# A 32-pair graph-attention block on one core: f2 of 27 pairs reaches all partitions through device memory instead of wide transposes

## The chip, the cores and the metric

The kernel runs on one core of one Trainium2 chip. The metric is device microseconds of one launch. The kernel before has a median of 737.5 us over 3 runs (737.5 to 737.52).

## The reference, cut to what matters

```python
h = relu(layernorm(x))                        # x: [64, 128, 256]
Wh = einsum('bnf,hfo->bhno', h, W_heads)      # 4 heads of 256 columns
f1 = einsum('bhno,ho->bhn', Wh, a[:, :O])
f2 = einsum('bhno,ho->bhn', Wh, a[:, O:])
e = f1[:, :, :, None] + f2[:, :, None, :]
e = where(e > 0, e, 0.01 * e)
e = where(adj[None, None] > 0, e, -1e9)
attn = softmax(e, axis=-1)
h1 = elu(einsum('bhnm,bhmo->bhno', attn, Wh)) # heads side by side: 1024 columns
out = elu(the same attention, one head, weights W_out, on h1)
y = relu(out @ w1 + b1) @ w2 + b2 + out
return x + layernorm(y) * gamma + beta
```

The score of row n and column m is f1[n] + f2[m]. f1 is a number per row, thus per partition. f2 runs along the columns and has to stand on all 128 partitions.

## The kernel before

The 64 graphs are worked as 32 pairs p of two graphs b = 0, 1. Every fp32 product is split into three products of a high and a low part. One pair passes these stages, each a function of the pair:

- SP (`load_x`, `load_residual`, `store`): loads x twice (for the layernorm, and for the residual) and stores the result, 256 KB each.
- VectorE (DVE) `statistics1`, `aggregate1`, `normalize1`; TensorE (PE) `transpose_h` (4 transposes of 128x128 into `wh_ps`); ScalarE (ACT) `h_hi` and DVE `h_lo` split it.
- PE `project(p, b, g)`: six products of 344 columns. The 1032 columns are the 1024 of Wh, four of f1 and four of f2. ACT `copy_projection` (the first by DVE `copy_first_projection`) brings them to `wh`.
- PE `spread_f2(p, b)`: four transposes of 128x128, one for each head, whose input is the one column f2 of that head repeated 128 times. They put f2 on all partitions of the PSUM bank `sc_ps[:, b]`. DVE `mask_f2` adds the mask and takes the row maximum, ACT `leaky_scores` adds f1.
- DVE `negate_shift`, ACT `softmax_exp`, DVE `invert_sums`, GpSimd (POOL) `normalize_prob`; PE `transpose_prob` into the same bank `sc_ps[:, b]`, ACT `copy_probT`; PE `attend` (8 products) into `at_ps`; ACT `elu_exp`, DVE `clip_exp`, `elu`; ACT `hc_hi_part`, DVE `hc_lo_part`.
- PE `project_out` (24 products), then the second attention with `spread_g`, `leaky_scores2`, `softmax_exp2`, `transpose_prob2`, `attend2`; ACT `elu_exp2`, DVE `elu2` (writes `o2`); PE `transpose_o`; ACT `oT_hi_part`, DVE `oT_lo_part`; PE `feed_forward1`, ACT `ff_relu`, DVE `ff_lo_part`, PE `feed_forward2`; DVE and POOL finish the second layernorm and DVE `add_up` writes `out_sb`.

Each engine works through a list of such calls that is written out in the code: `opening()`, then `period(i)` for i = 5 to 28, then `closing()`. The index i of a period is a label of that engine's list alone. Every instruction waits in order on its own engine, and semaphores tie the engines together. The lists set the order of everything. `fill_start` and `fill_end` are products on constants at places of the opening and closing.

Of the kernel before, what the change touches and what calls it, by code (L numbers as in the profile page):

```python
# [44 lines left out]
def gat_block(nc, x, adj, W_heads, a_heads, W_out, a_out, w1, b1, w2, b2, gamma, beta, out):  # L45
    B, N, F = x.shape
    H, _, O = W_heads.shape
    P = 128
# [13 lines left out]

    with ExitStack() as ctx:
# [43 lines left out]
        wh = sb("wh", [3, 2, WC])  # L107
        masked = sb("masked", [2, H, N + 1])
# [105 lines left out]
        f2_spread = sem("f2_spread")  # L214
        masked_set = sem("masked_set")
# [83 lines left out]
        def _(sp):  # L299
# [20 lines left out]

            def store(p):
                sp.wait_ge(out_set, count(1, p, 1))
                sp.dma_start(out_pairs[p], out_sb[:, :, :]).then_inc(stored, 16)

            def opening():
                load_x(1)
                load_residual(1)
                load_x(2)
                load_x(3)
                load_x(4)  # L330
                load_x(5)
                load_x(7)
                load_residual(0)
                load_x(6)
                store(0)
                store(1)

            def period(i):
                load_residual(i - 3)
                load_x(i + 3)  # L340
                store(i - 3)

            def closing():
                load_residual(PAIRS - 5)
                load_residual(PAIRS - 6)
                load_residual(PAIRS - 4)
                store(PAIRS - 6)
                store(PAIRS - 5)
                load_residual(PAIRS - 3)
                load_residual(PAIRS - 2)  # L350
# [11 lines left out]
        def _(pe):  # L362
# [55 lines left out]

            def spread_g(p):
# [131 lines left out]
            def opening():  # L551
                spread_a_out()
                fill_start(0)
                project(0, 0, 0)
                project(0, 0, 1)
                project(0, 0, 2)
# [62 lines left out]
                project(4, 0, 2)
                spread_f2(3, 1)  # L620
                feed_forward2(0)
                transpose_prob(3, 0)
                transpose_prob2(1)
                attend(2, 1)
                attend2(1)
                project(4, 1, 0)
                project(4, 1, 1)
                project(4, 1, 2)
                project_out(2, 0)
                attend(3, 0)  # L630
                spread_f2(4, 0)
                transpose_o(1)
                transpose_h(5)
                project_out(2, 1)
                feed_forward1(1)
                spread_g(2)
                project(5, 0, 0)
                project(5, 0, 1)
                project(5, 0, 2)
                transpose_prob(3, 1)  # L640
                feed_forward2(1)
                transpose_prob2(2)
                project(5, 1, 0)
                project(5, 1, 1)
                spread_f2(4, 1)
                attend(3, 1)
                project(5, 1, 2)
                attend2(2)
                transpose_prob(4, 0)
                project_out(3, 0)  # L650
                transpose_o(2)
                transpose_h(6)
                attend(4, 0)
                feed_forward1(2)
                project_out(3, 1)
                transpose_prob(4, 1)
                spread_f2(5, 0)
                spread_g(3)
                feed_forward2(2)
                attend(4, 1)  # L660
                spread_f2(5, 1)
                project(6, 0, 0)
                project(6, 0, 1)
                transpose_prob2(3)
                project(6, 0, 2)
                attend2(3)
                project_out(4, 0)
                project(6, 1, 0)
                project(6, 1, 1)
                transpose_prob(5, 0)  # L670
                project(6, 1, 2)
                transpose_h(7)
                transpose_o(3)
                attend(5, 0)
                feed_forward1(3)

            def period(i):
                project_out(i - 1, 1)
                spread_f2(i + 1, 0)
                transpose_prob(i, 1)  # L680
                spread_g(i - 1)
                feed_forward2(i - 2)
                project(i + 2, 0, 0)
                project(i + 2, 0, 1)
                spread_f2(i + 1, 1)
                attend(i, 1)
                project(i + 2, 0, 2)
                transpose_prob2(i - 1)
                project(i + 2, 1, 0)
                attend2(i - 1)  # L690
                project_out(i, 0)
                project(i + 2, 1, 1)
                transpose_prob(i + 1, 0)
                transpose_o(i - 1)
                project(i + 2, 1, 2)
                transpose_h(i + 3)
                attend(i + 1, 0)
                feed_forward1(i - 1)

            def closing():  # L700
                spread_f2(PAIRS - 2, 0)
                transpose_prob(PAIRS - 3, 1)
# [1107 lines left out]
```

## Time and profile before

| | |
|---|---|
| median of the runs | 737.5 us |
| the profiled execution's own time | 738.19 us |
| its span, first to last instruction | 736.3 us |
| PE busy | 722.6 us (98%) |
| ACT busy | 581.6 us (79%) |
| DVE busy | 565.8 us (77%) |
| POOL busy | 225.3 us (31%) |
| moved by DMA | 29.34 MB |

A matmul's duration in the trace contains the time in which it overlaps with the one before it, so the number of matmuls times their mean is more than the time they take. In the chain that ended last every piece begins where the one before it ends; there the pace can be read.

### The profile page before, as it was taken

The numbers are of one execution on the slowest core, as the hardware profiler recorded it, in microseconds if no ns is written. First come the engines' busy times: TensorE is split into PE (matmuls) and PEld (weight loads), VectorE is DVE, ScalarE is ACT, GpSimd is POOL, SyncE is SP. The second block draws the span as 40 slices with busy tenths as digits, with TensorE's granted clock in tenths as the row PEclk, the third lists the DMA queues.
The fourth block names the chain that finished last, engine by engine and source line by source line (L and its number), as shares of the span: only waits on it lengthen the run. The fifth ranks groups of instructions, "written<-read, shape, count | busy, mean of one in ns | idle before, by whom it ended". The sixth has DMA issues, their size and how long they took to land.

```text
span 736.3 us, 16940 instructions
## 1 busy us (share of the span) xinstructions
PE 722.6 (98%) x5604; PEld 708.3 (96%) x5604; DVE 565.8 (77%) x1797; ACT 581.6 (79%) x1671; POOL 225.3 (31%) x274
## 2 busy tenths in 40 slices
PE   9999999999999999999999999999999999999984
PEld 5999999999999999999999999999999999999974
DVE  6786788777788777787877778877778787677775
ACT  3788778887887888888888888788888888889751
POOL 4322332233322133332123332213333212322323
PEclk9999999999999999999999999999999999999999
DMA  7100111101111101111110111110111110100011
GB/s 225 30 16 2 44 59 32 34 24 43 45 44 44 31 16 44 44 45 44 40 31 20 44 45 44 45 31 15 45 44 45 44 40 31 34 2 16 29 44 43
DMA packets 29722, 29.34 MB, mean 40 GB/s; under 512 B 1986, under 2 KB 29634, under 8 KB 29635
## 3 DMA queue, kind: packets, MB, share of 16 engines
q1 hardware_dynamic: 29088, 27.73, 12.5%
q8 instruction: 45, 0.74, 0.4%
q10 hardware_dynamic: 548, 0.53, 0.2%
q14 instruction: 41, 0.34, 0.1%
HBM read 19.87 MB, written 8.39 MB: 38 GB/s over the span
## 4 chain that ended last, share of the span: by engine, by line
PE 97%; DVE 1%; issue 1%; ACT 1%; POOL 0%; POOLq 0%; DVEq 0%; ACTq 0%
PE at_ps L444 16%; PE wh_ps L367 8%; PE wh_ps L368 8%; PE wh_ps L372 8%; PE mix_ps L367 8%; PE mix_ps L368 8%; PE mix_ps L372 8%; PE ffn_ps L367 4%; PE ffn_ps L368 4%; PE ffn_ps L372 4%; PE ffn_ps L478 4%; PE sc_ps L415 4%; PE sc_ps L433 4%; PE wh_ps L382 2%; PE ffn_ps L487 2%; PE ffn_ps L525 1%
## 5 line engine op out<-in xcount | busy, mean ns | idle before, releaser
L1669 POOL TENSOR_TENSOR prob<-prob,pinv 128x512 f32<-128x512 f32 x64 | 70.7, 1104 | 247.9 <-DVE pinv L1182 247.9
L367 PE MATMUL mix_ps<-wo_hi,hc_hi 128*128 128x258 f32 x512 | 131.4, 294 | 0.6 <-ACT probT L846 0.6
L367 PE MATMUL wh_ps<-wh_hi,hT_hi 128*128 128x344 f32 x384 | 130.9, 343 | 0.0
L368 PE MATMUL mix_ps<-wo_lo,hc_hi 128*128 128x258 f32 x512 | 125.3, 282 | 0.0
L444 PE MATMUL at_ps<-probT,wh 128*128 128x128 f32 x1024 | 124.8, 275 | 0.0
L368 PE MATMUL wh_ps<-wh_lo,hT_hi 128*128 128x344 f32 x384 | 122.9, 322 | 0.0
L444 PEld LDWEIGHTS at_ps<-probT,wh 128*128 128x128 f32 x1024 | 119.6, 192 | 0.0
L816 ACT ACTIVATE prob<-score,nshift 128x128 f32<-128x128 f32 x256 | 99.7, 396 | 0.5 <-DVE nshift L1178 0.5
L367 PEld LDWEIGHTS mix_ps<-wo_hi,hc_hi 128*128 128x128 f32 x512 | 96.9, 189 | 1.5 <-issue 0.8
L368 PEld LDWEIGHTS mix_ps<-wo_lo,hc_hi 128*128 128x128 f32 x512 | 96.9, 189 | 0.8
L372 PE MATMUL wh_ps<-wh_hi,hT_lo 128*128 128x344 f32 x384 | 92.4, 321 | 0.0
L852 ACT ACTIVATE e<-at_ps 128x1024 f32<-128x1024 f32 x64 | 65.3, 1021 | 29.7 <-PE at_ps L444 29.7
L802 ACT COPY wh<-wh_ps 128x344 f32<-128x344 f32 x160 | 70.7, 444 | 16.3 <-PE wh_ps L372 16.2
L807 ACT ACTIVATE score<-masked,wh 128x129 f32<-128x129 f32 x256 | 82.2, 400 | 0.7 <-DVE masked L1170 0.7
L1200 DVE TENSOR_TENSOR hc_lo<-y,hc_hi 128x1024 fp32r<-128x1024 f32 x64 | 77.7, 1214 | 1.7 <-ACT hc_hi L858 1.7
L1194 DVE TENSOR_TENSOR y<-at_ps,e 128x1024 f32<-128x1024 f32 x64 | 77.9, 1217 | 0.2
L1661 POOL TENSOR_TENSOR veps<-mv,eps_row 128x2 f32<-128x2 f32 x64 | 14.2, 221 | 202.7 <-DVE mv L1300 180.3
L1263 DVE TENSOR_TENSOR oT_lo<-ffn_ps,oT_hi 128x512 fp32r<-128x512 f32 x32 | 22.1, 691 | 67.6 <-ACT oT_hi L877 67.4
L368 PEld LDWEIGHTS wh_ps<-wh_lo,hT_hi 128*128 128x128 f32 x384 | 73.4, 191 | 0.0
L367 PEld LDWEIGHTS wh_ps<-wh_hi,hT_hi 128*128 128x128 f32 x384 | 73.3, 191 | 0.0
L372 PE MATMUL mix_ps<-wo_hi,hc_lo 128*128 128x258 f32 x512 | 71.6, 283 | 0.0
L858 ACT CAST hc_hi<-y 128x1024 fp32r<-128x1024 f32 x64 | 66.8, 1044 | 2.8 <-DVE y L1194 2.6
(102 smaller groups left out, 1712.6 us busy)
## 6 DMA issues: line engine op xcount, KB each, us to landing
x_sb<-in_x SPq DMA_DIRECT2D x32, 256.0 KB, 2.8
xr<-in_x SPq DMA_DIRECT2D x32, 256.0 KB, 2.9
out<-out_sb SPq DMA_DIRECT2D x32, 256.0 KB, 2.2
wo_raw<-in_L_gnn_W_out SPq DMA_DIRECT2D x1, 1024.0 KB, 8.1
wh_raw<-in_L_gnn_W_heads SPq DMA_DIRECT2D x2, 256.0 KB, 4.7
wh_raw<-in_L_gnn_W_heads ACTq DMA_DIRECT2D x2, 256.0 KB, 5.3
w_raw<-in_L_gnn_w SPq DMA_DIRECT2D x2, 256.0 KB, 7.7
b_b<-in_L_gnn_b SPq DMA_DIRECT2D x1, 128.0 KB, 6.7
```

The lines of the kernel that those rows point to most:

```text
L367: pe.matmul(dst, w_hi[c], m_hi[c], start=(c == 0), stop=False)
L368: pe.matmul(dst, w_hi[c], m_lo[c], start=False, stop=False)
L372: last = pe.matmul(dst, w_lo[c], m_hi[c], start=False, stop=(c == n - 1))
L444: last = pe.matmul(at_v[:, c * N:(c + 1) * N], wh[:, p % 3, b, c * P:(c + 1) * P], probT[:, b, c // 2, :], start=True, stop=True)
L802: act.copy(wh[:, p % 3, b, g * GW:(g + 1) * GW], wh_ps[:, (3 * b + g) % 2, 0:GW]).then_inc(wh_set, 1)
L807: last = act.activation(score[:, b, h, :], masked[:, b, h, :], ACT.Prelu, bias=wh[:, p % 3, b, F1 + h:F1 + h + 1], alpha=ALPHA)
L816: last = act.activation(prob[:, b, h, :], score[:, b, h, 0:N], ACT.Exp, bias=nshift[:, b, h:h + 1], accum_out=psum_row[:, b, h:h + 1])
L852: act.activation(e1[:, b, :], at_v, ACT.Exp).then_inc(e1_set, 1)
L858: act.copy(hc_hi[:, b, :, :].rearrange("p c n -> p (c n)"), y1[:, b, :]).then_inc(hc_hi_set, 1)
L1194: dve.tensor_tensor(y1[:, b, :], at_v, e1[:, b, :], ALU.max).then_inc(y1_set, 1)
L1200: dve.tensor_tensor(hc_lo[:, b, :, :].rearrange("p c n -> p (c n)"), y1[:, b, :], hc_hi[:, b, :, :].rearrange("p c n -> p (c n)").bitcast( ...
L1669: pool.tensor_tensor(prob[:, b, :, :], prob[:, b, :, :], pinv[:, b, :].rearrange("p (h m) -> p h m", m=1).to_broadcast([P, H, N]), ALU.mul ...
```

## The change

For pairs 3 to 29 (27 pairs, `hops(p)`) the eight wide transposes of `spread_f2` are gone. In their place stands a way in six steps: DVE `gather_f2` copies the eight columns f2 of both graphs into `f2_cols` [128, 8]; PE `rows_f2` turns them with one transpose into eight rows of 128 in the corner `f2_t` of the bank `sc_ps[:, 1]`; ACT `copy_f2_rows` brings these to SBUF; ACT `put_f2` issues a DMA of 4 KB to device memory; SP `fetch_f2(p, b)` issues, for each graph, a DMA that reads four rows (2 KB) to each of the 128 partitions (256 KB); DVE `mask_f2` reads `f2_bc` in SBUF instead of the PSUM bank. Pairs 0, 1, 2, 30 and 31 keep `spread_f2`, and g keeps `spread_g`. The lists of all five engines are ordered anew, the opening and closing too; the number of fills is the same.

```diff
+    f2_dram = nc.dram_tensor("f2_dram", [2 * H, N], F32, kind="Internal").ap()
+    HOP_FIRST, HOP_END = 3, PAIRS - 2
...
+        f2_cols = sb("f2_cols", [2, H])
+        f2_rows = sb("f2_rows", [N])
+        f2_bc = sb("f2_bc", [2, H, N])
...
+        f2_t = sc_ps[0:2 * H, 1, 0:N]
...
+        def hops(p):
+
+            return HOP_FIRST <= p < HOP_END
+
+        def hopped(p):
+
+            return min(max(p - HOP_FIRST, 0), HOP_END - HOP_FIRST)
...
+            def fetch_f2(p, b):
+                sp.wait_ge(f2_stored, count(16, hopped(p), 16))
+                if hopped(p) > 0:
+                    sp.wait_ge(masked_set, count(2, p - 1, b + 1))
+                sp.dma_start(f2_bc[:, b, :, :].rearrange("p h n -> p (h n)"),
+                             f2_dram[b * H:(b + 1) * H, :].rearrange("(u h) n -> u (h n)", u=1).to_broadcast([P, H * N])).then_inc(f2_in[b], 16)
...
             def period(i):
-                load_residual(i - 3)
-                load_x(i + 3)
-                store(i - 3)
+                fetch_f2(i - 1, 0)
+                fetch_f2(i - 1, 1)
+                load_x(i + 2)
+                load_residual(i - 2)
+                store(i - 4)
...
+            def rows_f2(p):
+
+                pe.wait_ge(f2_cols_set, count(1, hopped(p), 1))
+                if later(p, 2):
+                    pe.wait_ge(probT_set, count(2, p - 2, 2))
+                if later(p, 1) and not hops(p - 1):
+                    pe.wait_ge(masked_set, count(2, p - 1, 2))
+                pe.transpose(f2_t, f2_cols[:, :, :].rearrange("p b h -> p (b h)"), ident[:, :]).then_inc(f2_rows_done, 1)
...
+                if hops(p) and later(p, 1):
+                    pe.wait_ge(probT_set, count(2, p - 1, b + 1))
+                if b == 1 and hops(p + 1):
+                    pe.wait_ge(f2_rows_set, count(1, hopped(p + 1), 1))
...
             def period(i):
+                feed_forward1(i - 5)
+                project_out(i - 4, 1)
+                project(i - 1, 0, 2)
+                spread_g(i - 4)
+                feed_forward2(i - 5)
+                project(i - 1, 1, 0)
+                transpose_prob(i - 3, 1)
+                project(i - 1, 1, 1)
+                project(i - 1, 1, 2)
+                transpose_prob2(i - 4)
+                attend(i - 3, 1)
+                transpose_h(i)
+                rows_f2(i - 1)
+                attend2(i - 4)
+                project_out(i - 3, 0)
+                transpose_prob(i - 2, 0)
+                transpose_o(i - 4)
+                project(i, 0, 0)
+                project(i, 0, 1)
+                attend(i - 2, 0)
...
+            def copy_f2_rows(p):
+                act.wait_ge(f2_rows_done, count(1, hopped(p), 1))
+                if hopped(p) > 0:
+                    act.wait_ge(f2_stored, count(16, hopped(p), 0))
+                act.copy(f2_rows[0:2 * H, :], f2_t).then_inc(f2_rows_set, 1)
+
+            def put_f2(p):
+                if hopped(p) > 0:
+                    for b in range(2):
+                        act.wait_ge(f2_in[b], count(16, hopped(p), 0))
+                act.wait_ge(f2_rows_set, count(1, hopped(p), 1))
+                act.dma_start(f2_dram, f2_rows[0:2 * H, :]).then_inc(f2_stored, 16)
...
             def period(i):
+                copy_projection(i, 1, 0)
+                softmax_exp2(i - 3)
+                copy_probT(i - 2, 1)
+                hc_hi_part(i - 2, 0)
+                copy_projection(i, 1, 1)
+                copy_projection(i, 1, 2)
+                copy_probT2(i - 3)
+                softmax_exp(i - 1, 0)
+                copy_f2_rows(i)
+                put_f2(i)
+                h_hi(i + 1)
+                elu_exp2(i - 3)
+                elu_exp(i - 2, 1)
+                leaky_scores(i - 1, 1)
+                copy_probT(i - 1, 0)
+                oT_hi_part(i - 3)
+                copy_projection2(i - 2, 0)
+                hc_hi_part(i - 2, 1)
+                softmax_exp(i - 1, 1)
+                copy_projection(i + 1, 0, 1)
+                elu_exp(i - 1, 0)
+                ff_relu(i - 3)
+                copy_projection2(i - 2, 1)
                 copy_projection(i + 1, 0, 2)
+                leaky_scores(i, 0)
+                leaky_scores2(i - 2)
...
+            def gather_f2(p):
+                dve.wait_ge(wh_set, count(5, p, 5))
+                if hopped(p) > 0:
+                    dve.wait_ge(f2_rows_done, count(1, hopped(p), 0))
+                dve.tensor_copy(f2_cols[:, :, :], wh[:, p % 3, :, F2:F2 + H]).then_inc(f2_cols_set, 1)
...
-                dve.wait_ge(f2_spread, count(2, p, b + 1))
+                if hops(p):
+                    dve.wait_ge(f2_in[b], count(16, hopped(p), 16))
+                else:
+                    dve.wait_ge(f2_spread, count(2, p - hopped(p), b + 1))
...
-                    last = dve.tensor_tensor_reduce(masked[:, b, h, 0:N], sc_ps[:, b, h * N:(h + 1) * N], mask[:, :], 1.0, -BIG,
+                    f2 = f2_bc[:, b, h, :] if hops(p) else sc_ps[:, b, h * N:(h + 1) * N]
+                    last = dve.tensor_tensor_reduce(masked[:, b, h, 0:N], f2, mask[:, :], 1.0, -BIG,
```

The list of DVE in a period of the changed kernel reads, in order: `scale_gamma(i-3)`, `add_up(i-3)`, `invert_sums2(i-2)`, `gather_f2(i+1)`, `mask_f2(i,1)`, `hc_lo_part(i-1,0)`, `invert_sums(i,0)`, `h_lo(i+2)`, `elu2(i-2)`, `clip_exp(i-1,1)`, `elu(i-1,1)`, `negate_shift(i,1)`, `oT_lo_part(i-2)`, `copy_first_projection(i+2)`, `statistics1(i+3)`, `hc_lo_part(i-1,1)`, `invert_sums(i,1)`, `mask_f2(i+1,0)`, `ff_lo_part(i-2)`, `clip_exp(i,0)`, `aggregate1(i+3)`, `elu(i,0)`, `scores2(i-1)`, `normalize1(i+3)`, `add_residual(i-2)`, `negate_shift2(i-1)`, `statistics2(i-2)`, `negate_shift(i+1,0)`, `aggregate2(i-2)`.

On PE of the kernel before, in a period, behind the last eight products of `project_out`: L415 is `spread_f2`, L433 `transpose_prob`, L425 `spread_g`.

```order
L372 MATMUL mix_ps<-wo_hi,hc_lo 128x258 [waits hc_lo_set]
L372 MATMUL mix_ps<-wo_hi,hc_lo 128x258 x7
L415 MATMUL sc_ps<-ident,wh 128x128 [waits probT_set,wh_set]
L415 MATMUL sc_ps<-ident,wh 128x128 x3
L433 MATMUL sc_ps<-ident,prob 128x128 [waits prob_set]
L433 MATMUL sc_ps<-ident,prob 128x128 x3
L425 MATMUL mix_ps<-ident,wh 128x128 [waits probT2_set,wh2_set]
L425 MATMUL mix_ps<-ident,wh 128x128
```

On PE of the changed kernel, in a period: L521 is `transpose_prob2`, L496 `attend`, L421 `transpose_h`, L465 `rows_f2`, L530 `attend2`, L406 the start of `project_out`.

```order
L521 MATMUL mix_ps<-ident,prob 128x128
L496 MATMUL at_ps<-probT,wh 128x128 [waits wh_set,y1_set,wh_first_set,probT_set]
L496 MATMUL at_ps<-probT,wh 128x128 x7
L421 MATMUL wh_ps<-ident,hn 128x128 [waits wh_set,hn_set]
L421 MATMUL wh_ps<-ident,hn 128x128 x3
L465 MATMUL sc_ps<-ident,f_cols 8x128 [waits probT_set,f2_cols_set]
L530 MATMUL ffn_ps<-wh,probT 128x256 [waits y2_set,probT2_set]
L530 MATMUL ffn_ps<-wh,probT 128x256
L406 MATMUL mix_ps<-wo_hi,hc_hi 128x258 [waits probT2_set,hc_hi_set]
```

Four wide transposes stood at two places of a period before; the changed period has none, and one instruction of 8x128 between `transpose_h` and `attend2`.

On ACT of the kernel before, around `h_hi` (L775): L877 is `oT_hi_part`, L816 `softmax_exp`, L852 `elu_exp`, L886 the first part of `ff_relu`.

```order
L877 CAST oT_hi<-ffn_ps 128x512 [waits ff1_done,oT_done]
L816 ACTIVATE prob,psum_row<-score,nshift 128x128 [waits probT_done,nshift_set]
L816 ACTIVATE prob,psum_row<-score,nshift 128x128 x3
L775 ACTIVATE hT_hi<-wh_ps 128x512 [waits wh_done,hT_done]
L852 ACTIVATE e<-at_ps 128x1024 [waits y1_set,at_done]
```

On ACT of the changed kernel, around `h_hi` (L823): L907 is `copy_probT2`, L877 `softmax_exp`, L856 `copy_f2_rows`, L863 the DMA of `put_f2`, L925 `elu_exp2`, L913 `elu_exp`.

```order
L850 COPY wh<-wh_ps 128x344 [waits wh_done] x2
L907 COPY probT<-mix_ps 128x256 [waits at2_done,probT2_done]
L877 ACTIVATE prob,psum_row<-score,nshift 128x128 [waits probT_done,nshift_set]
L877 ACTIVATE prob,psum_row<-score,nshift 128x128 x3
L856 COPY f_rows<-sc_ps 8x128 [waits f2_stored,f2_rows_done]
L863 DMA f_dram<-f_rows 8x128 [waits f2_rows_set,f2_in_1,f2_in_0]
L823 ACTIVATE hT_hi<-wh_ps 128x512 [waits wh_done,hT_done]
L925 ACTIVATE e<-ffn_ps,pinv 128x256 [waits pinv2_set,at2_done]
L925 ACTIVATE e<-ffn_ps,pinv 128x256
L913 ACTIVATE e<-at_ps 128x1024 [waits y1_set,at_done]
```

A copy and a DMA issue now stand between `softmax_exp` and `h_hi`, and `elu_exp2` has moved behind `h_hi`.

## Rows read from the trace of the kernel before

**Rows 1.** The page: busy time, share of the span and instructions of each engine.

```profile
PE 722.6 (98%) x5604; PEld 708.3 (96%) x5604; DVE 565.8 (77%) x1797; ACT 581.6 (79%) x1671; POOL 225.3 (31%) x274
```

**Rows 2.** Busy time by stretch: us, then each engine, PE's clock, DMA share, GB/s.

```profile
300.00:321.75 21.75, 21.75 (x174) 21.57 (x173) 17.07 (x55) 17.96 (x53) 6.54 (x8) 1.00 0.14 38
```

**Rows 3.** The chain that ended last, PE from 304 us: start, duration.

```profile
304.80 0.16 PE wh_ps L367
...
305.75 0.44 PE wh_ps L382 x4
306.19 1.79 PE at_ps L444 x16
...
327.94 1.79 PE at_ps L444 x16
```

**Rows 4.** The same chain, from 61 us: the products of attend2.

```profile
61.23 0.87 PE ffn_ps L478 x4
```

**Rows 5.** PE in order of time, around spread_f2: start, duration.

```profile
309.22 0.28 PE L367 MATMUL mix_ps<-wo_hi,hc_hi 128*128 128x258 f32 x1
...
312.09 0.60 PE L415 MATMUL sc_ps<-ident,wh 128*128 128x128 f32 x4
312.52 0.60 PE L433 MATMUL sc_ps<-ident,prob 128*128 128x128 f32 x4
```

**Rows 6.** Groups by shape: busy us, mean ns of one, idle before and its releaser.

```profile
L415 PE MATMUL sc_ps<-ident,wh 128*128 128x128 f32 x256 | 38.3, 272 | 0.0
L1170 DVE CUSTOM_DVE_ANT_0 masked<-sc_ps,mask 128x128 f32<-128x128 f32 x256 | 58.7, 285 | 3.0 <-PE sc_ps L415 2.9
L846 ACT COPY probT<-mix_ps 128x256 f32<-128x256 f32 x32 | 12.0, 374 | 6.0 <-PE mix_ps L469 2.5
```

**Rows 7.** ACT in order of time, a period: start, duration.

```profile
300.16 0.83 ACT L864 ACTIVATE e<-ffn_ps,pinv 128x256 f32<-128x256 f32 x2
300.88 0.44 ACT L802 COPY wh<-wh_ps 128x344 f32<-128x344 f32 x1
301.20 1.29 ACT L807 ACTIVATE score<-masked,wh 128x129 f32<-128x129 f32 x4
...
304.40 0.59 ACT L840 COPY probT<-sc_ps 128x512 f32<-128x512 f32 x1
...
305.83 0.59 ACT L877 CAST oT_hi<-ffn_ps 128x512 fp32r<-128x512 f32 x1
306.31 0.41 ACT L816 ACTIVATE prob<-score,nshift 128x128 f32<-128x128 f32 x1
...
307.86 0.59 ACT L775 ACTIVATE hT_hi<-wh_ps 128x512 fp32r<-128x512 f32 x1
308.34 1.02 ACT L852 ACTIVATE e<-at_ps 128x1024 f32<-128x1024 f32 x1
```

**Rows 8.** ACT's queue at the start: two DMA issues in one row.

```profile
1.30 0.96 ACTq L779 DMA_DIRECT2D wh_raw<-in_L_gnn_W_heads  x2
```

**Rows 9.** DVE in order of time: the parts of elu2, elu, clip_exp.

```profile
301.02 0.43 DVE L1251 TENSOR_SCALAR e<-e 128x512 f32<-128x512 f32 x1
301.48 0.88 DVE L1257 SCALAR_TENSOR_TENSOR o<-ffn_ps,pinv,e 128x256 f32<-128x256 f32 x2
...
311.56 1.22 DVE L1194 TENSOR_TENSOR y<-at_ps,e 128x1024 f32<-128x1024 f32 x1
...
320.58 0.68 DVE L1187 TENSOR_SCALAR e<-e 128x1024 f32<-128x1024 f32 x1
```

**Rows 10.** The chain at 724 us: from DVE's end to PE's start.

```profile
724.07 0.14 issue
```

**Rows 11.** DMA issues: count, KB each, median us from issue to landing.

```profile
x_sb<-in_x SPq DMA_DIRECT2D x32, 256.0 KB, 2.8
out<-out_sb SPq DMA_DIRECT2D x32, 256.0 KB, 2.2
b_b<-in_L_gnn_b SPq DMA_DIRECT2D x1, 128.0 KB, 6.7
```

More of the change, by code:

```diff
@@ L630, in opening @@
[L630 to L675, printed above, removed]
@@ L677, in period @@
-            def period(i):
[L678 to L698, printed above, removed]
@@ L964, in opening @@
-                hc_hi_part(2, 0)
-                copy_probT2(1)
+                copy_projection2(1, 0)
+                copy_f2_rows(3)
+                put_f2(3)
+                oT_hi_part(0)
+                hc_hi_part(1, 1)
+                elu_exp(2, 0)
+                copy_projection(4, 0, 1)
+                softmax_exp(2, 1)
+                ff_relu(0)
+                copy_projection2(1, 1)
+                hc_hi_part(2, 0)
+                copy_projection(4, 0, 2)
+                leaky_scores(3, 0)
@@ L971, in opening @@
-                softmax_exp(3, 1)
-                elu_exp2(1)
-                hc_hi_part(2, 1)
-                copy_projection(4, 1, 1)
-                copy_projection2(2, 0)
-                oT_hi_part(1)
-                copy_projection(4, 1, 2)
+                oT_hi_part(1)
+                copy_projection2(2, 0)
+                copy_f2_rows(4)
+                hc_hi_part(2, 1)
+                put_f2(4)
+                softmax_exp(3, 1)
+                elu_exp(3, 0)
+                copy_projection(5, 0, 1)
@@ L978, in opening @@
+                ff_relu(1)
+                copy_projection2(2, 1)
+                copy_projection(5, 0, 2)
                 leaky_scores(4, 0)
-                h_hi(5)
-                elu_exp(3, 0)
-                copy_projection2(2, 1)
-                ff_relu(1)
                 leaky_scores2(2)
-                copy_projection(5, 0, 1)
-                copy_projection(5, 0, 2)
-                softmax_exp2(2)
-                softmax_exp(4, 0)
-                copy_probT(3, 1)
-                hc_hi_part(3, 0)
@@ L990, in opening @@
-                copy_projection(5, 1, 0)
-                copy_probT2(2)
-                elu_exp(3, 1)
-                elu_exp2(2)
-                copy_probT(4, 0)
-                leaky_scores(4, 1)
-                copy_projection(5, 1, 1)
-                copy_projection2(3, 0)
-                oT_hi_part(2)
-                hc_hi_part(3, 1)
-                softmax_exp(4, 1)
-                elu_exp(4, 0)
-                h_hi(6)
-                ff_relu(2)
-                copy_projection(5, 1, 2)
@@ L1478, in opening @@
                 mask_f2(4, 1)
[L1479 to L1504 removed]
+                invert_sums2(2)
@@ new lines, in opening @@
+                gather_f2(5)
+                scale_gamma(1)
+                hc_lo_part(3, 0)
+                invert_sums(4, 0)
+                h_lo(6)
+                elu2(2)
+                clip_exp(3, 1)
+                elu(3, 1)
+                add_up(1)
+                negate_shift(4, 1)
+                copy_first_projection(6)
+                oT_lo_part(2)
+                hc_lo_part(3, 1)
+                invert_sums(4, 1)
+                clip_exp(4, 0)
+                elu(4, 0)
@@ new lines, in period @@
+                h_lo(i + 2)
+                elu2(i - 2)
+                clip_exp(i - 1, 1)
+                elu(i - 1, 1)
+                negate_shift(i, 1)
+                oT_lo_part(i - 2)
+                copy_first_projection(i + 2)
+                statistics1(i + 3)
+                hc_lo_part(i - 1, 1)
+                invert_sums(i, 1)
+                mask_f2_ready(i + 1, 0)
+                mask_f2(i + 1, 0)
+                ff_lo_part(i - 2)
+                clip_exp(i, 0)
+                aggregate1_ready(i + 3)
```

745 lines of the change are left out of this document (384 added, 361 removed).

## The prediction

> **What bounds the kernel now.** I read the page's first part, then busy time by stretch, then the chain that ended last. PE is busy for 722.6 of 736.3 us; ACT and DVE stand at 79% and 77% [rows 1]. By stretches PE is full in the middle, at a clock of 1.00, while in the same 21.75 us ACT has 17.96 us of work and DVE 17.07 [rows 2]. The chain is PE work alone in the middle, and one `attend` comes again after 327.94 - 306.19 = 21.75 us [rows 3]: a period, thus a pair. So a pair costs what its PE instructions cost one behind the other, and there the durations must be read as paces, from start to start. A projection is 305.75 - 304.80 = 0.95 us, `attend` 1.79, four transposes 0.44 [rows 3], `attend2` 0.87 [rows 4], a `project_out` 312.09 - 309.22 = 2.87, and `spread_f2` 312.52 - 312.09 = 0.43, which is 0.109 for one wide transpose [rows 5]. The waits before `masked` on DVE add up to 3.0 us in the whole kernel [rows 6], so the masks aren't what PE waits for.
>
> **The term that counts, PE.** A pair that hops loses eight wide transposes, 8 x 0.109 = 0.87 us, and gains `rows_f2`. No row shows a transpose of eight columns. Its output is 128 columns wide like that of the wide one, and I price it as that, 0.109 (bounds 0.03, if only the eight columns count, and 0.27, the full duration of a transpose standing alone [rows 6]). Net 0.76 us a pair, 27 pairs: 20.6 us (bounds 16.1 and 22.7). The period becomes 20.99 us.
>
> The row of L415 says 272 ns for each of the 256 [rows 6], the pace says 109. The Trainium skill, in "TensorE: Matmul & The Clock Gate", Part 4, gives about 275 ns for a transpose inside a kernel. Its figure agrees with the duration of the row, not with the pace, and a sum by it (7 x 275 ns x 27) would take off 52 us instead of 20.6.
>
> **The work that is added elsewhere.** `gather_f2` on DVE, 128x8 elements, is in no row; one mask over 128x128 is 0.285 us [rows 6], which I take as its upper bound, 0.1 as the lower. It stands behind `invert_sums2` and waits for the last `copy_projection`. `mask_f2` from SBUF: priced as before, 0.285 each [rows 6]; twice that would be 8 x 0.22 = 1.8 us more on a DVE with 21.0 - 17.1 = 3.9 us of room. `copy_f2_rows` on ACT: 374 ns for 256 columns [rows 6] and 0.44 us for 344 [rows 7] give 0.8 ns a column, so an estimate of 0.27 for 128. `put_f2`: one issue of ACT's queue is 0.96 / 2 = 0.48 us [rows 8], and ACT stands still meanwhile. ACT gains 0.75 us a period and has 17.96 + 0.75 = 18.7 of 21.0. Neither engine becomes the bound by its sum.
>
> **The waits, walked through a period.** I lay the changed lists side by side, with time 0 where PE ends `project(i-1,1,0)`.
>
> The tight place is `transpose_o(i-4)`. PE has before it two projections 1.90, `transpose_prob` 0.43, `transpose_prob2` 0.22, `attend` 1.79, `transpose_h` 0.43, `rows_f2` 0.11, `attend2` 0.87, `project_out` 2.87, `transpose_prob` 0.43: it gets there at 9.05. What it waits for there is `o2`, and the chain to it begins at the same 0 on ACT, which works without a gap: `copy_projection` 0.32, `softmax_exp2` 0.78 (half of `softmax_exp`), `copy_probT` and `hc_hi_part` 1.43 (304.40 to 305.83), two copies 0.64, `copy_probT2` 0.27, `softmax_exp` 1.55, `copy_f2_rows` 0.27, the issue 0.48, `h_hi` 0.48, `elu_exp2` 0.83, together 7.05 [rows 6, 7, 8]. Then `elu2` on DVE, 0.46 + 0.88 [rows 9], and 0.14 to PE's start [rows 10]: 8.53, and about 0.1 for the handovers. The cover is 0.4 us, where the added copy and issue take 0.75 of the path. Queued behind `transpose_o` are two projections and an `attend`, so a lack of cover is paid by PE once a period.
>
> The other places have more. `rows_f2` is reached at 4.8: the last `copy_projection` ends at 3.2, `gather_f2` at 3.4 to 3.6, so 1.0 or more. `attend(i-2,0)` comes 0.43 + 1.90 behind `transpose_o`, at 11.4, and needs `elu(i-3,1)`, which stands behind `elu2` (8.4), `clip_exp` 0.68 and its own 1.22 [rows 9], at about 10.4: 1.0. `copy_f2_rows` needs `rows_f2` at 4.9, and ACT is there at 5.0: nothing.
>
> The hop itself: `put_f2` is issued at 5.3. The write lands after 2.2 (the store of 256 KB), the two broadcasts are issued 0.48 apart and land after 2.8 (a load of 256 KB) [rows 11]: at 10.8 and 11.3. The bound from above is 6.7 (the broadcast of b2, in the crowded start) [rows 11], thus 14.7. DVE asks for the first in `mask_f2(i-1,0)`, behind `invert_sums(i-2,1)`, which needs ACT's `elu_exp`, `leaky_scores` 1.2, `copy_probT`, `oT_hi_part`, `copy_projection2`, `hc_hi_part` and `softmax_exp` behind the 7.05: 5.9 more, so at 13.2. Cover 2.4 us. If the broadcast takes 6.7, the mask is 1.5 late, and what stands next on DVE, `ff_lo_part`, waits for `feed_forward1` and `ff_relu` until 16.1 anyway; masks of 0.86 that start by 15.2 cost nothing. The second graph's mask comes in the next period. SP's queue is in order: behind the two fetches stand `load_x`, `load_residual` and `store(i-4)`, and the latter waits for `add_up`, at about 3 of the next period. The next fetch is wanted at 7.5, so it isn't held up.
>
> **Opening and closing.** PE's content there shrinks only by the pairs counted, the fills are the same in number, and PE's gaps (736.3 - 722.6 = 13.7 us [rows 1]) belong to the chain of the first and last pairs, which keeps its links. I take 0, with 1.5 us either way.
>
> **The sum.** Against the profiled execution's own 738.19 us: 738.19 - 20.6 = 717.6. The median of the runs is 0.7 lower, so 716.9; forecast 717.0 us.
>
> **Rivals.**
>
> *ACT's chain has no cover left.* For it: 0.4 us is made of paces, and ACT's three semaphores at `put_f2` and the wait on its own copy are in no row. Each 0.1 us beyond the cover costs 24 x 0.1 = 2.4 us. If the issue takes 0.96 instead of 0.48, the excess is 0.1; with 0.2 for waits, 0.3: 717 + 7.2 = 724. Against it: the one row of such issues gives 0.48.
>
> *The hop comes too late (slower).* The place is `mask_f2(i-1,0)`. Up to 15.2, thus a hop of 9.9 us from issue to landing, nothing is late; `ff_lo_part` has 1.9 us more until `feed_forward2` asks for it; beyond 11.8 PE waits, and from 11.8 + 0.76 = 12.6 us the kernel is slower than before. At 14 us it is 717 + 24 x 2.2 = 770. Against it: the rows make a hop of 5.5 to 9.4.
>
> *Another engine binds, the period stays at 21.75:* 737.5. Against it: 18.7 and 17.3 us of work in 21.0.
>
> *A transpose holds PE for its whole 272 ns:* 717 - 27 x 7 x 0.163 = 686. Against it: the pace in rows 5, and 256 x 0.272 would be 70 us of PE where the group has 38.3 busy.
>
> *The ends gain:* the new order of the closing shortens gaps, 714 to 715.5.
>
> **How the numbers follow.** Forecast 0.66 (716 to 719); ACT's chain 0.20 (719 to 726); the ends gain 0.07; the hop late 0.03; another engine 0.03; whole transposes 0.01. The range 714.5 to 723 leaves out the upper part of the second case (0.05), the last three and a little of the ends: 0.13 or so. A measurement of this kernel tells 0.2% (1.5 us) from no change. Faster: 0.66 + 0.19 + 0.07 + 0.01, about 0.94; same 0.02; slower 0.04.
>
> **What the changed profile would show.** A period of 21.0 us between two `attend`, PE at 97 to 98%; one instruction L465 per hopped pair at a pace of 0.11; L856 on ACT 0.27 to 0.3 long and the issue behind it 0.4 to 0.55; landings of 2 to 3 us; no wait of DVE at L1249 on the broadcast. Gaps of PE before L539 (`transpose_o`) with ACT or DVE as releaser would show the second case; waits of DVE on `f_bc` above 2 us the third. The prediction is wrong if the period isn't within 0.1 us of 21.0.

## The result, and the profile after

| | before | after |
|---|---|---|
| median of the runs | 737.5 us (4 runs, 737.31 to 737.52) | 717.5 us (4 runs, 717.46 to 717.59) |
| the profiled execution's own time | 738.19 us | 717.46 us |
| its span | 736.3 us | 715.7 us |

The kernel before has 4 runs, not 3. The ratio is 0.9726, with a 95% interval of 0.9714 to 0.9738. The profiled execution became 20.7 us shorter; 20.6 was forecast. The first part of the page, against [rows 1]:

```profile
PE 701.9 (98%) x5415; PEld 686.9 (96%) x5415; DVE 616.5 (86%) x1824; ACT 577.4 (81%) x1698; POOL 232.8 (33%) x274
```

PE has 5604 - 5415 = 189 instructions less, which is 27 x 7, and is 20.7 us less busy. The whole gain is there. DVE, which got 27 small copies, is 50.7 us *more* busy. That was not forecast, and it is the one surprise of this profile.

Now a stretch of one period in the middle, against [rows 2]: us, then busy time of PE, PEld, DVE, ACT and POOL, PE's clock, DMA share and GB/s.

```profile
300.00:321.00 21.00, 21.00 (x168) 20.81 (x167) 19.19 (x56) 17.81 (x55) 6.89 (x8) 1.00 0.21 63
```

PE is still full and still at a clock of 1.00. ACT has 17.8 of 21.0 us, DVE 19.2. DMA carries 63 GB/s instead of 38. The period is read on PE in order of time (start, duration), where `transpose_h` (L421) of one pair and of the next stand one period apart:

```profile
313.51 0.60 PE L421 MATMUL wh_ps<-ident,hn 128*128 128x128 f32 x4
313.95 0.27 PE L465 MATMUL sc_ps<-ident,f_cols 128*8 128x128 f32 x1
314.06 1.03 PE L530 MATMUL ffn_ps<-wh,probT 128*128 128x256 f32 x4
...
318.23 0.60 PE L539 MATMUL ffn_ps<-ident,o 128*128 128x128 f32 x4
...
334.52 0.60 PE L421 MATMUL wh_ps<-ident,hn 128*128 128x128 f32 x4
```

It is 334.52 - 313.51 = 21.01 us, and over 24 periods the mean is 20.98. `rows_f2` (L465) takes 0.27 us by its record and 314.06 - 313.95 = 0.11 by its pace. No row shows PE waiting before `attend2` behind it or before `transpose_o` (L539). The next three lines are the hop, on ACT in order of time:

```profile
314.43 0.24 ACT L856 COPY f_rows<-sc_ps 8x128 f32<-8x128 f32 x1
314.77 0.27 ACTq L863 DMA_DIRECT2D f_dram<-f_rows  x1
315.14 0.60 ACT L823 ACTIVATE hT_hi<-wh_ps 128x512 fp32r<-128x512 f32 x1 [0.48 <-ACT f_rows L856]
```

The copy is 0.24 us and the issue 0.27, but `h_hi` starts 315.14 - 314.43 = 0.71 us after the copy does. The rest is ACT's wait for its own copy, which the bracket of the third row names. SP issues the two broadcasts, and the list of DMA issues gives size and median time to landing (against [rows 11]):

```profile
315.99 0.81 SPq L349 DMA_DIRECT2D f_bc<-f_dram  x2
```

```profile
f_bc<-f_dram SPq DMA_DIRECT2D x54, 256.0 KB, 3.8
x_sb<-in_x SPq DMA_DIRECT2D x32, 256.0 KB, 4.1
xr<-in_x SPq DMA_DIRECT2D x32, 256.0 KB, 2.8
out<-out_sb SPq DMA_DIRECT2D x32, 256.0 KB, 2.2
```

SP was released by the write at most 315.99 - 314.77 = 1.22 us after its issue. The broadcasts need 3.8 us (3.0 to 4.9), together 5.0 us. The load of x, now queued behind them, went from 2.8 to 4.1 us. In the periods nothing waits for it.

DVE shows where its 50.7 us come from. Its rows and those of POOL, in order of time, masks 128x128 at L1249:

```profile
301.53 0.17 DVE L1261 RECIPROCAL pinv<-psum_row 128x4 f32<-128x4 f32 x1
301.62 0.26 DVE L1249 CUSTOM_DVE_ANT_0 masked<-f_bc,mask 128x128 f32<-128x128 f32 x1
301.81 1.17 DVE L1249 CUSTOM_DVE_ANT_0 masked<-f_bc,mask 128x128 f32<-128x128 f32 x1
302.90 1.38 DVE L1249 CUSTOM_DVE_ANT_0 masked<-f_bc,mask 128x128 f32<-128x128 f32 x1
304.21 0.28 DVE L1249 CUSTOM_DVE_ANT_0 masked<-f_bc,mask 128x128 f32<-128x128 f32 x1
```

```profile
301.78 1.04 POOL L1752 TENSOR_TENSOR prob<-prob,pinv 128x512 f32<-128x512 f32 x1 [3.15 <-DVE pinv L1261]
302.78 1.34 POOL L1772 TENSOR_TENSOR xrb<-xr,beta_b 128x512 f32<-128x512 f32 x1
```

Of four equal masks the first and the last take 0.26 and 0.28 us, the two between 1.17 and 1.38. These two lie beside `normalize_prob` (301.78 to 302.82) and `add_residual` (302.78 to 304.12) of POOL, and each ends 0.16 us behind one of these instructions. `normalize_prob` waits for the very `pinv` that DVE writes just ahead of the mask, so the two engines start together in every period. Of all 216 masks from SBUF in the trace, 46 take 1.08 to 1.39 us. Each of these overlaps one of the two POOL instructions and ends 0.15 to 0.16 us behind it. The other 170 take 0.26 to 0.32 us. The groups of masks, busy us and mean ns of one, against [rows 6]:

```profile
L1249 DVE CUSTOM_DVE_ANT_0 masked<-f_bc,mask 128x128 f32<-128x128 f32 x216 | 94.5, 493 | 0.3 <-issue 0.2
...
L1249 DVE CUSTOM_DVE_ANT_0 masked<-sc_ps,mask 128x128 f32<-128x128 f32 x40 | 9.2, 286 | 5.0 <-PE sc_ps L454 5.0
```

The masks are 94.5 + 9.2 - 58.7 = 45.0 us more of DVE's 50.7. The 27 copies of `gather_f2`, 0.17 us each, are 4.6, and 1.1 us are spread over the rest.

### The profile page after: what moved, and what is told of

It is laid out like the page before. It is cut to its first block and busy times, and to the rows that moved or that the text cites. A ratio compares the mean times of both kernels' runs of the same rounds, so it can differ in the third digit from the quotient of the medians.

```text
span 715.7 us, 16855 instructions
## 1 busy us (share of the span) xinstructions
PE 701.9 (98%) x5415; PEld 686.9 (96%) x5415; DVE 616.5 (86%) x1824; ACT 577.4 (81%) x1698; POOL 232.8 (33%) x274
## 5 line engine op out<-in xcount | busy, mean ns | idle before, releaser
L1752 POOL TENSOR_TENSOR prob<-prob,pinv 128x512 f32<-128x512 f32 x64 | 67.6, 1057 | 224.5 <-DVE pinv L1261 224.5
L406 PE MATMUL mix_ps<-wo_hi,hc_hi 128*128 128x258 f32 x512 | 131.3, 293 | 0.0
L406 PE MATMUL wh_ps<-wh_hi,hT_hi 128*128 128x344 f32 x384 | 128.8, 339 | 0.0
L496 PE MATMUL at_ps<-probT,wh 128*128 128x128 f32 x1024 | 124.8, 275 | 0.4 <-DVE y L1273 0.4
L496 PEld LDWEIGHTS at_ps<-probT,wh 128*128 128x128 f32 x1024 | 120.5, 192 | 0.6 <-issue 0.6
L877 ACT ACTIVATE prob<-score,nshift 128x128 f32<-128x128 f32 x256 | 99.9, 402 | 0.6 <-DVE nshift L1257 0.6
L406 PEld LDWEIGHTS mix_ps<-wo_hi,hc_hi 128*128 128x128 f32 x512 | 96.8, 189 | 0.8
L1249 DVE CUSTOM_DVE_ANT_0 masked<-f_bc,mask 128x128 f32<-128x128 f32 x216 | 94.5, 493 | 0.3 <-issue 0.2
L850 ACT COPY wh<-wh_ps 128x344 f32<-128x344 f32 x160 | 68.0, 445 | 32.7 <-PE wh_ps L411 32.5
L406 PEld LDWEIGHTS wh_ps<-wh_hi,hT_hi 128*128 128x128 f32 x384 | 73.1, 190 | 1.7 <-issue 1.7
L913 ACT ACTIVATE e<-at_ps 128x1024 f32<-128x1024 f32 x64 | 65.8, 1029 | 2.8 <-PE at_ps L496 2.6
```

The lines of the kernel that those rows point to most:

```text
L406: pe.matmul(dst, w_hi[c], m_hi[c], start=(c == 0), stop=False)
L496: last = pe.matmul(at_v[:, c * N:(c + 1) * N], wh[:, p % 3, b, c * P:(c + 1) * P], probT[:, b, c // 2, :], start=True, stop=True)
L850: act.copy(wh[:, p % 3, b, g * GW:(g + 1) * GW], wh_ps[:, (3 * b + g) % 2, 0:GW]).then_inc(wh_set, 1)
L877: last = act.activation(prob[:, b, h, :], score[:, b, h, 0:N], ACT.Exp, bias=nshift[:, b, h:h + 1], accum_out=psum_row[:, b, h:h + 1])
L1249: last = dve.tensor_tensor_reduce(masked[:, b, h, 0:N], f2, mask[:, :], 1.0, -BIG, ALU.add, ALU.max, masked[:, b, h, N:N + 1])
L1752: pool.tensor_tensor(prob[:, b, :, :], prob[:, b, :, :], pinv[:, b, :].rearrange("p (h m) -> p h m", m=1).to_broadcast([P, H, N]), ALU.mul ...
```

## The experiments

Each is an edit of the changed kernel. Ratios are to the kernel before on the same chip.

**The transposes given back.** Is the gain the seven transposes, or the new order?

```diff
-                pe.transpose(f2_t, f2_cols[:, :, :].rearrange("p b h -> p (b h)"), ident[:, :]).then_inc(f2_rows_done, 1)
+                for _ in range(8):
+                    last = pe.transpose(f2_t, f2_cols[:, :, :].rearrange("p b h -> p (b h)"), ident[:, :])
+                last.then_inc(f2_rows_done, 1)
```

> Edit: the changed kernel, but rows_f2 does its one transpose of 8 columns eight times over; orders, hop and waits stay. Theory (PE is full, its content alone is the time): 27 pairs x 7 x 0.109 us = 20.6 us come back, 717.5 becomes 738.1, and a period in the trace is 21.75 us. Rival (the gain came from the new orders, and PE has hidden room): less than half of it comes back, under 728.

Measured: 737.86 us (10 runs), ratio 0.9999 (0.9989 to 1.0008). PE in order of time:

```profile
322.39 0.60 PE L421 MATMUL wh_ps<-ident,hn 128*128 128x128 f32 x4
322.83 1.04 PE L466 MATMUL sc_ps<-ident,f_cols 128*8 128x128 f32 x8
...
344.17 0.60 PE L421 MATMUL wh_ps<-ident,hn 128*128 128x128 f32 x4
```

This period is 344.17 - 322.39 = 21.78 us and the mean of 24 is 21.74, beside 21.75 before the change. The 189 transposes cost 737.86 - 717.5 = 20.4 us: 0.108 each. The new order, the broadcasts and the masks from SBUF, taken together, neither gain nor cost anything that can be measured.

**ACT's chain, a short and a long addition.** Both put one more copy behind `put_f2(i)`:

```diff
+                act.copy(pad[0:2 * H, 0:N], ident[0:2 * H, :])
```

> Edit: one more copy of 8x128 on ScalarE between put_f2 and h_hi, in the 24 periods. Theory (transpose_o has 0.24 to 0.4 us of cover in the trace): the copy takes 0.15 to 0.24 us of the chain, below the cover, so 717.5 within 1 us. Rival (no cover is left): 24 x 0.2 = 4.8 us, 722.

Measured: 717.55 us, ratio 0.9726 (0.9709 to 0.9742). Hidden.

```diff
+                act.copy(pad[:, :], wo_raw[:, 0:4, :].rearrange("p c o -> p (c o)"))
```

> Edit: one more copy of 128x1024 on ScalarE between put_f2 and h_hi, in the 24 periods, 0.95 us each. Theory (the chain ScalarE, elu2, transpose_o is 0.24 to 0.4 us short of binding): 0.55 to 0.7 us of it are paid by PE in each period, 24 x 0.55 to 0.7 = 13 to 17 us, 730.7 to 734.5, with gaps of PE before transpose_o. Rival A (ScalarE has 2 us of idle time a period and takes it up): 717.5. Rival B (all of it is paid): 24 x 0.95 = 23 us, 740.

Measured: 729.45 us, ratio 0.9887 (0.9873 to 0.9902); 11.95 us more, 0.50 in each of 24 periods, a little less than expected. ACT, and PE where it pays:

```profile
319.61 0.27 ACTq L864 DMA_DIRECT2D f_dram<-f_rows  x1
319.92 1.05 ACT L1064 COPY pad<-wo_raw 128x1024 f32<-128x1024 f32 x1 [0.42 <-ACT f_rows L857]
320.88 0.59 ACT L824 ACTIVATE hT_hi<-wh_ps 128x512 fp32r<-128x512 f32 x1
```

```profile
322.68 0.60 PE L486 MATMUL sc_ps<-ident,prob 128*128 128x128 f32 x4
322.69 0.88 DVE L1338 SCALAR_TENSOR_TENSOR o<-ffn_ps,pinv,e 128x256 f32<-128x256 f32 x2
...
323.63 0.65 PE L540 MATMUL ffn_ps<-ident,o 128*128 128x128 f32 x4 [0.35 <-DVE o L1338]
```

The copy has moved `h_hi` from 0.37 us behind the issue (315.14 - 314.77) to 1.27 (320.88 - 319.61), so by 0.90. PE lost 0.50 of it, at `transpose_o`, waiting for `o2`: from the start of `transpose_prob` (L486) to that of `transpose_o` it is 323.63 - 322.68 = 0.95 us, where the changed kernel had 0.43 (317.80 to 318.23). The 0.35 of the bracket counts from the recorded end of `transpose_prob`, which overlaps with what follows. The cover was 0.90 - 0.50 = 0.4 us, as the prediction had it, at the place it had named.

**The mask away from POOL.** `mask_f2(i+1,0)` goes ahead of `invert_sums(i,1)`, thus ahead of what releases `normalize_prob`:

```diff
-                invert_sums(i, 1)
                 mask_f2_ready(i + 1, 0)
                 mask_f2(i + 1, 0)
+                invert_sums(i, 1)
```

> Edit: on VectorE mask_f2(i+1,0) stands before invert_sums(i,1) instead of behind it, so that GpSimd's normalize_prob, which invert_sums releases, starts behind the masks. Theory (a mask that reads f2 and mask both from SBUF stands still while a GpSimd instruction runs): its instructions of 1.2 to 1.4 us go back to 0.29, VectorE's busy time falls from 616.5 to about 566 us, and the total stays at 717.5 because PE is the bound. Rival 1 (the long masks come from the DMA writes into f2_bc): they stay long. Rival 2 (VectorE's 50 us cost time): the total falls by 1 us or more.

Measured: 717.47 us, ratio 0.972 (0.9706 to 0.9735). The page, and the masks by their line (ns: least, median, most):

```profile
PE 701.9 (98%) x5415; PEld 686.8 (96%) x5415; DVE 577.0 (81%) x1824; ACT 577.2 (81%) x1698; POOL 231.4 (32%) x274
```

```profile
L1249 DVE CUSTOM_DVE_ANT_0 masked<-f_bc,mask x216: 260/289/320, 74.3 to 624.6; 128x128 f32<-128x128 f32 x108
```

No mask is longer than 0.32 us, and DVE lost 39.5 of the 50.7 us, by nothing but an exchange of two neighbours. It fell less than expected: the 4.6 us of `gather_f2` stay, and `ff_lo_part`, which also reads two tiles of SBUF and now lies beside POOL, went from 22.1 to 27.9 us:

```profile
304.07 0.93 DVE L1350 TENSOR_TENSOR ff_lo<-ff,ff_hi 128x512 fp32r<-128x512 f32 x1 [1.99 <-ACT ff_hi L953]
```

```profile
303.15 1.29 POOL L1772 TENSOR_TENSOR xrb<-xr,beta_b 128x512 f32<-128x512 f32 x1
```

The rival of that expectation, that the DMA writes into `f2_bc` lengthen the masks, is refuted too. The broadcasts are still there and land after 3.8 us as before the exchange. In the changed kernel the last landing ahead of the long masks of 301.81 to 304.28 is at 299.9, and the next issue of SP at 304.15.

The time is the same: the 39.5 us were in DVE's idle time, and without them nothing is won.

**The hop, longer by one to four legs.** LEGS extra copies of the 4 KB within device memory, each awaited, stand ahead of the broadcasts:

```diff
+    LEGS = 1  # 2, 3, 4
...
+                    for k in range(LEGS):
+                        sp.dma_start(f2_leg[k + 1], f2_leg[k]).then_inc(f2_moved[k], 16)
+                        sp.wait_ge(f2_moved[k], count(16, hopped(p), 16))
```

> Edit: before its first fetch of a pair SP copies the eight rows once more, from device memory to device memory, and waits for it; the fetches read the copy. The hop gets longer by one DMA of 4 KB, about 1.5 to 2.5 us. Theory (the first broadcast lands about 2.9 us before mask_f2 asks for it): hidden, 717.5 within 1 us. Rival (the hop is already on the path): 24 x 1.5 to 2.5 us, above 750.

> Edit: two further copies of the eight rows, 1.9 us each by the runs before, so the hop is 3.8 us longer, about 9 us in all. Theory (nothing is late up to a hop of 9.9 us, from the prediction; three copies, about 11 us, cost 20.6 us): 717.5 to 720, the part over 717.5 from the first hop of the opening. Rival (the price grows in proportion to the legs, a third of it from each): 731.

> Edit: the same with three copies one behind the other, 4.5 to 7.5 us longer. Theory (slower rival of the prediction): the cover of 2.9 us up to mask_f2 and some 1 to 2 us behind it is passed, PE waits 1 to 3 us in each of 24 periods, 740 to 790, and VectorE's idle time ahead of the masks shows the DMA as releaser. Rival (VectorE and ScalarE have room enough to run behind): below 725.

> Edit: four further copies, a hop of about 13 us. Theory (with three copies the hop stands at the limit: most periods of that trace last 21.0 to 21.15 us, some over 22): each further 1.9 us is now paid in full in 24 periods, 738 + 24 x 1.6 to 1.9 us = 776 to 784 us. Rival (late masks find VectorE free of GpSimd and the lists run on with less): 750 to 765.

| legs | median us | ratio (95%) | the 24 periods in the trace, from one `transpose_h` to the next |
|---|---|---|---|
| 1 | 717.66 | 0.9727 (0.9711 to 0.9744) | as without |
| 2 | 721.04 | 0.9771 (0.9758 to 0.9785) | 21.95, 22.51, 21.16, then 20.94 to 21.02 |
| 3 | 738.08 (10 runs, 736.89 to 742.82) | 1.0015 (0.9998 to 1.0031) | 26.15, 25.51, then 17 of 20.94 to 21.26 and five of 21.90 to 22.68 |
| 4 | 800.79 (795.3 to 806.22) | 1.0851 (1.0802 to 1.09) | 28.54, 26.86, then 22.0 to 25.5; mean of the 24 23.66 |

One leg is hidden. Two legs cost 3.5 us, nearly all in the opening and the first three periods: the later periods are unchanged, but the first mask from the broadcast stands waiting (and PE for ACT's `wh` behind it):

```profile
77.16 0.29 DVE L1259 CUSTOM_DVE_ANT_0 masked<-f_bc,mask 128x128 f32<-128x128 f32 x1 [2.76 <-DMA f_bc<-f_leg]
```

With three legs, one hop in the middle from issue to mask, and the issues with their landing times:

```profile
309.99 0.27 ACTq L873 DMA_DIRECT2D f_dram<-f_rows  x1
...
321.17 0.29 DVE L1259 CUSTOM_DVE_ANT_0 masked<-f_bc,mask 128x128 f32<-128x128 f32 x1 [3.29 <-DMA f_bc<-f_leg]
```

```profile
f_leg<-f_dram SPq DMA_DIRECT2D x27, 4.0 KB, 1.9
f_bc<-f_leg SPq DMA_DIRECT2D x54, 256.0 KB, 3.9
```

This hop is 321.17 - 309.99 = 11.2 us long, and by the median all of the gain is gone. But most of it is lost before the third period. The profiled execution, the longest of the ten, took 742.82 - 717.46 = 25.4 us more than that of the changed kernel, and 14.4 of these had been lost by the end of the second of the 24 periods (`transpose_h` at 139.07 instead of 124.68). There PE waited, and 1.5 us behind the end of the wait its granted clock fell to 0.50, the lower of its two levels (1.2 GHz), so that `attend` took 3.57 us instead of 1.95. The rows, and busy times and clock of that stretch:

```profile
82.44 0.42 PE L416 MATMUL wh_ps<-wh_hi,hT_hi 128*128 128x344 f32 x1 [2.68 <-ACT wh L860]
...
84.00 3.57 PE L506 MATMUL at_ps<-probT,wh 128*128 128x128 f32 x16
```

```profile
84.00:87.30 3.30, 3.30 (x18) 3.30 (x17) 3.21 (x10) 2.16 (x10) 1.80 (x3) 0.50 0.05 16
```

With one or two legs the granted clock stays at 1.00 until the closing. With three legs 10.2 us are at 0.50 ahead of the closing, with four 34.1. At half the clock that is up to 5.1 and 17.1 us of time.

The waits of DVE on the broadcast, and of PE on DVE, in total, times and longest, first with three legs, then with four:

```profile
DVE masked L1259 <- DMA f_bc<-f_leg: 88.6, 27, 5.3
...
PE ffn_ps L416 <- DVE ff_lo L1360: 10.4, 8, 2.3
```

```profile
DVE masked L1259 <- DMA f_bc<-f_leg: 138.8, 27, 6.7
...
PE ffn_ps L416 <- DVE ff_lo L1360: 44.4, 26, 4.2
```

With two legs the row of DVE reads 30.1 us. From two to three its wait grows by 58.5 us and the profiled execution by 742.82 - 721.51 = 21.3: most is still covered. From three to four the wait grows by 50.2 (27 x 1.9) and the profiled execution by 795.3 - 742.82 = 52.5. The two are alike, but not because every microsecond of the hop is one of the kernel: 44.4 - 10.4 = 34.0 us are PE's waits at `feed_forward2` for `ff_lo_part` behind the late mask, about 5 other waits of PE, and up to 12 the lower clock. By the medians this leg costs 62.7 us. The times of these two kernels spread over 6 and 11 us, where no other spreads over more than 3.7. With four legs the longer runs have the lower mean clock (795.3 us at 0.977, 806.22 at 0.969); with three legs there is no such order, and what makes the spread is open.

**The fills.** `fill_start(1)` to `fill_start(7)`, 14 products on constants in the opening (28 instructions in the trace), are left out.

```diff
-                fill_start(1)
...
-                fill_start(7)
```

> Edit: the changed kernel without fill_start(1) to fill_start(7) of the opening (14 products on constants, 14 x 0.22 = 3.1 us of PE). Theory (they fill waits that would be there anyway): 717.5 within 1 us, with gaps of PE of 3 us in all between 23 and 50 us. Rival (PE is full there too and they are pure content): 714.4.

Measured: 716.97 us (716.85 to 717.1), ratio 0.9718 (0.9703 to 0.9732). PE's fills held 28 x 0.11 = 3.1 us, but the median is only 0.5 us lower, and the interval overlaps that of the changed kernel (0.9714 to 0.9738), so a gain is not established. Most of what they filled comes back as waits: from 20 to 60 us PE is now idle for 2.0 us, with waits of 1.0 and 0.5 us before `project` for ACT's `h_hi` and `copy_projection`.

**Both together**, the mask ahead and no fills, beside the changed kernel once more on the same chip:

> Edit: the masks ahead of invert_sums and no fill_start(1) to (7), both together on the changed kernel. Theory (the first gives VectorE room that nobody waits for, the second gave 0.5 us): 717.0, as without the fills alone. Rival (the freed VectorE lets the opening run closer): 716.4 or less.

> The changed kernel as it is, on the same chip as e8: 717.5. It measures how much of a difference of 0.5 us is the chip's.

Measured: 717.07 us (716.84 to 717.25), ratio 0.9716 (0.9703 to 0.9729), against 717.56 us (716.23 to 719.91), ratio 0.9727 (0.971 to 0.9744). The run of 719.91 us had a mean granted clock of 0.946, that of 716.23 one of 0.999, the other two 0.994 and 0.995. The intervals overlap. It is the better one by its median, by 0.5 us, but this measurement does not establish it.

## Why the prediction was right, and where its steps were off

**PE's term.** The period was forecast at 20.99 us and is 20.98; one transpose was priced at 0.109 us, and giving seven back costs 0.108 each. An eight-column transpose holds PE as long as a wide one, 0.11 by its pace. So the price followed the 128 columns that come out, not the eight that go in, and of the two bounds of 0.03 and 0.27 neither was near. (The lower bound of the saving, 16.1 us, should read 27 x 0.60 = 16.2, and the chances of "faster" add up to 0.93, not 0.94; nothing hangs on either.) The figure of about 275 ns from the Trainium skill ("TensorE: Matmul & The Clock Gate", Part 4) agrees with the record of L465, 272 ns, and again not with the time that it takes from PE.

**ACT's chain.** Forecast: 0.27 for the copy, 0.48 for the issue, 0.75 in all. Measured: 0.24, 0.27, and 0.20 of waits between and behind them, 0.71 in all. The sum is right because two errors cancel: the issue was priced from a row of two issues that was too long, and the wait on its own copy was left out. The cover of 0.4 us at `transpose_o` holds: `o2` is ready at 316.97 + 0.88 = 317.85,

```profile
316.97 0.88 DVE L1336 SCALAR_TENSOR_TENSOR o<-ffn_ps,pinv,e 128x256 f32<-128x256 f32 x2
```

PE could start 0.14 later, at 317.99, and starts at 318.23. That row's distance is 0.24; the long copy found 0.90 - 0.50 = 0.40. Part of the difference is the 0.14: behind the long copy `o2` is ready at 322.69 + 0.88 = 323.57 and PE starts 0.06 later. The rival that gave this place 2 chances in 10 was a fair one: some 0.5 us more on this chain is enough to lose time.

**The hop.** Two terms were mis-sized in opposite directions. The write was priced like a store of 256 KB, 2.2 us, and is through after 1.2; the broadcast like a load of 256 KB, 2.8, and takes 3.8. The sum was 5.5 for the first broadcast and is 5.0. DVE was to ask for the mask 13.2 - 5.3 = 7.9 us after the issue. It does so after 322.58 - 314.77 = 7.8:

```profile
322.58 0.27 DVE L1249 CUSTOM_DVE_ANT_0 masked<-f_bc,mask 128x128 f32<-128x128 f32 x1
```

No wait on `f_bc` stands in the profile after, as forecast.

**The limit of the late hop (the slower rival) was a little too generous in the periods, and left out the opening.** The prediction had PE waiting from a hop of 11.8 us and the kernel slower than before from 12.6. In the trace with three legs, the hops of the periods behind the second are, from issue to mask, 10.0 to 12.6 us long. Those up to 11.3 leave a period of at most 21.26 us. The five of 12.15 to 12.61 us are those of the five long periods, and cost 0.9 to 1.7 us each. So PE waits from about 11.2 us, 0.6 earlier than forecast; this limit is worked out from these periods alone. That is the smaller part. Ahead of it 14.4 us were lost in the opening and the first two periods, for which the prediction took the same cover as for a period. The rows of the changed kernel show it thinner there: DVE asks for the mask of the second hop 6.1 us after its issue (89.25 to 95.35), and the third hop lands only after 10.9 us, 0.6 ahead of its mask, because SP stands behind `store` until 110.73 and issues the broadcast at 111.22:

```profile
104.98 0.27 ACTq L863 DMA_DIRECT2D f_dram<-f_rows  x1
...
110.73 0.38 SPq L354 DMA_DIRECT2D out<-out_sb  x1
...
111.22 0.91 SPq L349 DMA_DIRECT2D f_bc<-f_dram  x2
...
116.47 0.29 DVE L1249 CUSTOM_DVE_ANT_0 masked<-f_bc,mask 128x128 f32<-128x128 f32 x1
```

The drop of the granted clock behind PE's waits was in no term either. In all, one leg (about 5.0 + 1.9 = 6.9) cost nothing, two (8.8) 3.5 us and three the whole gain. The place was right: DVE waits in `mask_f2(i-1,0)`, and PE then for `ff_lo_part`.

**The mask from SBUF was priced wrongly.** "Priced as before, 0.285 each" fails: 46 of the 216 masks took 1.08 to 1.39 us. The masks cost 45.0 us of DVE, 27 x 1.7, near the 1.8 us a pair that the text kept as its other case. It cost no time because DVE had 3.9 us of room in a period, as the text says, but that the long masks fell where nothing waits for them was luck, not a step of the prediction: at 19.2 of 21.0 us DVE is now the second fullest engine, ahead of ACT. The mechanism is read from the rows: only masks beside a POOL instruction are long, they end with it, and moved away from it none is. Before, with f2 in the PSUM bank, the mean was 285 ns [rows 6]. The Trainium skill has this in "SBUF — State Buffer", section "SBUF: two separate sides": a DVE instruction with two inputs in SBUF and a GpSimd instruction that reads SBUF share one pair of ports, and whichever starts first has it for its whole length. The trace agrees: the mask that starts at 301.62, ahead of `normalize_prob`, stays at 0.26 us, and the one at 302.90, behind the start of `add_residual`, outlasts the 1.34 us of that. Read ahead of time, the rule would have spoken for the higher price.

**Opening and closing.** Taken as 0, with 1.5 us either way: the own time fell by 20.7, and 24 full periods plus the other three hops at 0.76 make 20.6, so 0.1 is left for the ends. PE's gaps were 736.3 - 722.6 = 13.7 us and are 715.7 - 701.9 = 13.8. The closing has its gaps as before, with the clock lower at the end; first the kernel before, then the changed one:

```profile
720.00:736.30 16.30, 7.76 (x62) 7.06 (x61) 9.56 (x24) 2.65 (x7) 5.65 (x7) 0.89 0.14 49
```

```profile
680.00:700.00 20.00, 17.21 (x136) 16.22 (x136) 13.26 (x30) 9.17 (x21) 3.46 (x4) 1.00 0.10 28
700.00:715.70 15.70, 6.21 (x49) 5.43 (x47) 10.35 (x22) 2.02 (x5) 6.09 (x7) 0.79 0.15 50
```

Two later runs with a mean clock of 0.999 instead of 0.995, one of the changed kernel and one with the mask ahead, took 716.23 and 716.18 us, 1.3 less than the 717.5. No trace shows where in the run their clock differed.

Another engine as the bound (737.5 us) and whole transposes (686) are refuted by the first two experiments: extra work on ACT up to its cover is free, and 189 transposes cost 20.4 us, not 51.

## What to carry to other kernels

Where one engine is full without a gap, price each instruction by its pace in the chain, not by the duration in its record; here 0.109 us against 0.272, and the pace gave the result within 0.1 us. When an operand moves from PSUM to SBUF, look at what GpSimd does at that moment: the same DVE instruction can become four times as long, and an exchange of two calls undoes it. A way through device memory is free as long as its cover holds, and the cover is to be looked for in the opening too, where it was thinnest. Once PE has to wait, count its clock as well: here `attend` took 3.57 us instead of 1.95 behind such a wait.

## What the runs showed of the hardware that was not expected

- A DVE mask of 128x128 with both inputs in SBUF takes 0.26 to 0.32 us by itself and up to 1.39 beside a `TENSOR_TENSOR` of GpSimd; `ff_lo_part` became 0.93 us in the same way.
- A 4 KB write from SBUF to device memory released the waiting queue of SP 1.22 us after its issue; 4 KB from device memory to device memory took 1.9 us. A broadcast of 2 KB to 128 partitions (256 KB) took 3.8 us where plain loads of that size before took 2.8; two such broadcasts are issued 0.4 us apart, so this is not the time of one by itself.
- One DMA issue of ACT is 0.27 us.
- After a wait of 2.68 us PE's granted clock fell to 0.50, 1.5 us behind the end of the wait, and 16 products of `attend` took 3.57 us instead of 1.95.
